# Rotary attention: the stacks go through a DRAM tensor, the exponentials take 512 columns over a ring of three banks

## Time and profile before

| what | value |
| --- | --- |
| median of three runs | 1877.64 us (1874.15 to 1880.1) |
| profiled execution, its own time | 1876.44 us |
| its span | 1874.5 us |
| TensorE, VectorE, ScalarE, Pool busy in the span | 1550.0, 1112.4, 860.0, 471.5 us |
| TensorE's first and last score matmul with the stacks as inputs | 603.3 and 761.0 us from the start |
| TensorE waiting for the transfer of maxima rows, once, in the waits between 640 and 690 us | 8.4 us |
| transfer rate between 578 and 603 us, mean | 69 GB/s |
| best slices in 560 to 690 us (40 slices) | 130 and 143 GB/s |
| ScalarE, copy of 128 by 512 float32 from PSUM | 0.58 us |

### The profile page before, as it was taken

The page is one execution under the profiler, slowest core; times in us unless marked ns, Lnnn a source line. Parts: engine busy times, 40 slices in busy tenths (PEclk is TensorE's granted clock), DMA queues, the critical chain, the costliest instruction groups (busy, mean ns, idle before and its releaser), DMA issues. The chain is left out here.

```text
span 1874.5 us, 28964 instructions
## 1 busy us (share of the span) xinstructions
PE 1550.0 (83%) x10825; PEld 1034.8 (55%) x10825; DVE 1112.4 (59%) x1928; ACT 860.0 (46%) x1725; POOL 471.5 (25%) x590
## 2 busy tenths in 40 slices
PE   6649999999885779589988699999971899999835
PEld 4337777777772333334446577777741455555523
DVE  5868888894424767422222324343349788888876
ACT  3335654564441445300010144344411899999744
POOL 1699998998505310000000000000003000000000
PEclk8869999998777889789999899999976555555567
DMA  3221233322103320022223301001010000000010
GB/s 104 63 62 29 58 74 80 74 67 57 29 7 51 44 47 3 1 91 86 97 69 112 106 21 33 29 27 33 15 57 0 1 1 1 0 0 0 1 50 23
DMA packets 88873, 79.79 MB, mean 43 GB/s; under 512 B 57311, under 2 KB 71775, under 8 KB 88559
## 3 DMA queue, kind: packets, MB, share of 16 engines
q1 hardware_dynamic: 88271, 78.07, 15.8%
q10 hardware_dynamic: 504, 0.41, 0.2%
HBM read 64.43 MB, written 7.47 MB: 38 GB/s over the span
## 5 line engine op out<-in xcount | busy, mean ns | idle before, releaser
L426 POOL TENSOR_TENSOR a_x_blocks<-a_x_blocks,a_xt_blocks 64x31 f32<-64x31 f32 (+15 forms) x248 | 197.2, 795 | 19.4
L421 POOL TENSOR_TENSOR a_xt_blocks<-a_l_blocks,a_x_blocks 64x31 f32<-64x31 f32 (+15 forms) x248 | 176.4, 711 | 61.9 <-DMA a_l_blocks<-delta_blocks 42.1
L2581 DVE TENSOR_REDUCE e_top<-psum 128x1 f32<-128x1024 f32 x128 | 156.5, 1223 | 29.9 <-PE psum L2390 27.2
L1903 PE MATMUL psum<-c_xw,c_w_qkv 128*128 128x512 f32 x384 | 166.8, 597 | 3.0 <-DVE c_xw L1973 3.0
L2400 PEld LDWEIGHTS psum<-ident_bf,e_e_big 128*128 128x128 bf16 x1024 | 98.8, 141 | 123.9 <-DVE e_e_big L2590 115.0
L2341 POOL MEMSET e_q_int<- 128x2048 bf16 x1 | 1.8, 1804 | 613.5 <-SPq L2337 613.5
L2482 ACT ACTIVATE e_e<-psum,e_bias,e_q_scale 128x1024 f32<-128x1024 f32 x128 | 155.4, 1214 | 1.5 <-DVE e_bias L2585 1.4
L2400 PE MATMUL psum<-ident_bf,e_e_big 128*128 128x128 bf16 x1024 | 132.5, 311 | 13.4 <-DVE e_e_big L2590 11.5
L2390 PE MATMUL psum<-e_k_t,e_q_t 48*128 48x512 bf16 x256 | 131.7, 617 | 7.7 <-ACT e_e L2482 6.6
L2489 ACT COPY e_e_t<-psum 128x1024 bf16<-128x1024 bf16 x128 | 129.6, 1013 | 17.6 <-PE psum L2400 13.1
L1903 PEld LDWEIGHTS psum<-c_xw,c_w_qkv 128*128 128x128 f32 x384 | 73.5, 192 | 96.3 <-issue 92.5
(11 more groups left out here) (419 smaller groups left out, 3221.1 us busy)
## 6 DMA issues: line engine op xcount, KB each, us to landing
a_alpha<-delta_alpha SPq DMA_DIRECT2D x16, 512.0 KB, 5.1
c_mix<-expert_weights SPq DMA_DIRECT2D x16, 512.0 KB, 4.0
c_aw<-expert_weights SPq DMA_DIRECT2D x16, 512.0 KB, 3.8
c_w_qkv<-in_expert_qkv SPq DMA_DIRECT2D x16, 384.0 KB, 4.4
d_w_qkv<-in_heads_qkvo SPq DMA_DIRECT2D x16, 384.0 KB, 3.3
b_stack<-b_parts SPq DMA_DIRECT2D x90, 64.0 KB
a_w_qk<-in_delta_heads SPq DMA_DIRECT2D x8, 256.0 KB, 3.7
a_w_v<-in_delta_heads SPq DMA_DIRECT2D x8, 256.0 KB, 5.9
```

Of the source, the lines that this page charges most:

```text
L421: gp.tensor_tensor(outer[here, 0:below, 0:j + 1], l_blocks[here, j, j + 1:].unsqueeze(2).broadcast_to([LANES, below, j + 1]), x_blocks[her ...
L426: gp.tensor_tensor(x_blocks[here, j + 1:, 0:j + 1], x_blocks[here, j + 1:, 0:j + 1], outer[here, 0:below, 0:j + 1], ALU.subtract).then_inc ...
L1903: mm = nc.tensor.matmul(bank[2 * kind + half][:], w_slot[p][:, kind, ct, :], xw[p][:, ct, cols(half)], start=False, stop=True, skip_group_ ...
L2581: vec.tensor_reduce(top[u % 2][:], psum[:, 2 * (u % 2) * BANK:(2 * (u % 2) + 2) * BANK], AX.X, ALU.max).then_inc(top_ready, 1)
```

```diff
-def rotary_cross_attention(core, loads):
+def rotary_cross_attention(core, loads, stack_dram):
@@ -1159,12 +1160,13 @@
     Q_PARTS, K_PARTS = (0, 0, 0, 1, 1, 2), (0, 1, 2, 0, 1, 0)
     ROWS = len(Q_PARTS) * D
     ALL_ROWS = ROWS + 2
-    LOADS = 16 * 2 * len(Q_PARTS)
+    PUTS, LOADS = 16 * 3, 16 * 2
     STEPS = 8
     AHEAD = 12
     UNITS = STEPS * B
     VROW = 4 * 136
     psum, bank = core.psum, core.bank
+    ST_BANKS = (4, 5, 7)
     MIX = 6
     with ExitStack() as ctx:
         def sb(name, shape, dt=F32):
@@ -1200,8 +1202,9 @@
             sem(n) for n in ("cleared", "signed", "ones_in", "bias_made", "bias_ready"))
         q_made, k_made, v_made, q_read, k_read, v_read, k_turned = (
             sem(n) for n in ("q_made", "k_made", "v_made", "q_read", "k_read", "v_read", "k_turned"))
-        rotated, high_done, rest_done, mid_done, low_done, stack_in = (
-            two(n) for n in ("rotated", "high_done", "rest_done", "mid_done", "low_done", "stack_in"))
+        rotated, high_done, rest_done, mid_done, low_done, put_in = (
+            two(n) for n in ("rotated", "high_done", "rest_done", "mid_done", "low_done", "put_in"))
+        stack_in = [[sem(f"stack{j}_{p}_in") for p in range(PAIRS)] for j in range(2)]
         s_made, top_ready, top_high, top_low, top_turned, neg_kept, rows_in, st_made, exp_done, mixed = (
             sem(n) for n in ("s_made", "top_ready", "top_high", "top_low", "top_turned", "neg_kept", "rows_in",
                              "st_made", "exp_done", "mixed"))
@@ -1227,23 +1230,34 @@
         def over_pair(i):
             return enc[:, i, :].unsqueeze(1).broadcast_to([128, 2, P])
 
-        def send(eng, j, p, half, part):
-
-            for r, which in enumerate((Q_PARTS, K_PARTS)[j]):
-                if which == part:
-                    at = lower(half) + r * D
-                    eng.dma_start(stack[j][at:at + D, p].rearrange("d i b q -> d i (b q)"),
-                                  parts[j][64 * half:64 * (half + 1), part, :]).then_inc(stack_in[j], 16)
-
         with nc.Block() as block:
 
             @block.sync
             def _(sp):
-                def send_all(j, p, halves):
+                def put(j, p):
+
+
+                    if p > 1:
+                        sp.wait_ge(stack_in[j][p - 2], LOADS)
                     for part, done in enumerate((high_done, mid_done, low_done)):
                         sp.wait_ge(done[j], p + 1)
-                        for half in halves:
-                            send(sp, j, p, half, part)
+                        if j == 0:
+                            first = Q_PARTS.index(part)
+                            n = Q_PARTS.count(part)
+                            rows = parts[j][:, part, :].unsqueeze(1).broadcast_to([128, n, WIDE])
+                        else:
+                            n = part + 1
+                            first = (5, 3, 0)[part]
+                            rows = parts[j][:, 0:n, :]
+                        sp.dma_start(stack_dram[j, p % 2, first:first + n].rearrange("r q c -> q r c"), rows
+                                     ).then_inc(put_in[j], 16)
+
+                def load_stack(j, p):
+                    sp.wait_ge(put_in[j], PUTS * (p + 1))
+                    for half in range(2):
+                        at = lower(half)
+                        sp.dma_start(stack[j][at:at + ROWS, p].rearrange("k i b q -> k (i b q)"),
+                                     stack_dram[j, p % 2, :, 64 * half:64 * (half + 1)].rearrange("r (d i) c -> r d (i c)", d=D)).then_inc(stack_in[j][p], 16)
 
                 def send_rows(b):
                     sp.wait_ge(neg_kept, b + 1)
@@ -1258,15 +1272,17 @@
                     at = lower(half) + ROWS
                     sp.dma_start(stack[1][at:at + 2].rearrange("k a i b q -> k (a i) (b q)"),
                                  ones_bf[:].unsqueeze(1).broadcast_to([2, PAIRS * HALF, WIDE])).then_inc(ones_in, 16)
-                send_all(1, 0, (0, 1))
-                send_all(0, 0, (0,))
-                send_all(1, 1, (0, 1))
-                send_all(0, 1, (0, 1))
+                for p in range(2):
+                    for j in (1, 0):
+                        put(j, p)
+                    for j in (1, 0):
+                        load_stack(j, p)
                 for b in range(1, B):
                     send_rows(b)
                     if b < 3:
-                        send_all(1, b + 1, (0, 1))
-                        send_all(0, b + 1, (0, 1))
+                        for j in (1, 0):
+                            put(j, b + 1)
+                            load_stack(j, b + 1)
 
             @block.gpsimd
             def _(pool):
@@ -1285,7 +1301,7 @@
 
                 def split(j, p):
                     pool.wait_ge(rotated[j], p + 1)
-                    pool.wait_ge(stack_in[j], LOADS * p)
+                    pool.wait_ge(put_in[j], PUTS * p)
                     gp.tensor_copy(parts[j][:, 0, :], rot[j][:]).then_inc(high_done[j], 1)
                     split_rest(j, p)
                     pool.wait_ge(rest_done[j], p + 1)
@@ -1342,7 +1358,7 @@
                     p = b // 2
                     if k % (2 * STEPS) == 0:
                         for j in range(2):
-                            pe.wait_ge(stack_in[j], LOADS * (p + 1))
+                            pe.wait_ge(stack_in[j][p], LOADS)
                     if k == 1:
                         pe.wait_ge(bias_ready, 1)
                     if k > 1:
@@ -1379,10 +1395,10 @@
                     if s == 0:
                         pe.wait_ge(ones_in, 32)
                     if s > 0:
-                        pe.wait_ge(exp_done, s)
+                        pe.wait_ge(exp_done, 2 * s - 1)
                     for m in range(PT):
                         for half in range(2):
-                            at, dst = lower(half), 4 + half
+                            at, dst = lower(half), ST_BANKS[(2 * s + half) % 3]
                             mm = nc.tensor.matmul(bank[dst][:, m * P:(m + 1) * P],
                                                   stack[1][at:at + ALL_ROWS, p, i, b % 2, m * 128:(m + 1) * 128],
                                                   stack[0][at:at + ALL_ROWS, p, i, b % 2, :], start=True, stop=True)
@@ -1392,7 +1408,7 @@
 
                     b, j = n // 4, n % 4
                     if m == 0:
-                        pe.wait_ge(exp_done, 2 * n + 2)
+                        pe.wait_ge(exp_done, 4 * n + 4)
                         if j == 0:
                             pe.wait_ge(v_read, b // 2 + 1)
                             if b > 0:
@@ -1514,12 +1530,11 @@
                     nc.scalar.activation(neg_top[:], core.bank_bf(2 * turn_slot(b))[0:64, 0:128], ACT.Copy,
                                          scale=-1.0).then_inc(neg_kept, 1)
 
-                def exps(s):
-                    act.wait_ge(st_made, s + 1)
-                    if s > 3:
-                        act.wait_ge(mixed, 2 * ((s - 4) // 2) + 2)
-                    first = 2 * s % 8
-                    nc.scalar.activation(probs[:, first:first + 2].rearrange("p h m q -> p (h m q)"), two_banks(2),
+                def exps(n):
+                    act.wait_ge(st_made, n // 2 + 1)
+                    if n > 7:
+                        act.wait_ge(mixed, 2 * ((n - 8) // 4) + 2)
+                    nc.scalar.activation(probs[:, n % 8].rearrange("p m q -> p (m q)"), bank[ST_BANKS[n % 3]],
                                          ACT.Exp, scale=SCALE).then_inc(exp_done, 1)
 
                 def keep_mix(b):
@@ -1536,9 +1551,6 @@
                 high(0)
                 entry.odd_on_scalar(act, 5)
                 mid(0)
-                for part, done in enumerate((high_done, mid_done, low_done)):
-                    act.wait_ge(done[0], 1)
-                    send(act, 0, 0, 1, part)
                 entry.odd_on_scalar(act, 7)
                 keep_v(0)
                 keep_k(1)
@@ -1558,7 +1570,8 @@
                     b, u = s // STEPS, s % STEPS
                     if u == 2 and b > 0:
                         keep_mix(b - 1)
-                    exps(s)
+                    for n in range(2):
+                        exps(2 * s + n)
                     if u == 4 and b + 1 < B:
                         keep_neg(b + 1)
                 keep_mix(B - 1)
@@ -2908,6 +2921,7 @@
 
     delta_alpha = nc.dram_tensor("delta_alpha", [16 * B, S], F32).ap()
     delta_blocks = nc.dram_tensor("delta_blocks", [2, 3, 64, 1024], F32).ap()
+    rotary_stack = nc.dram_tensor("rotary_stack", [2, 2, 6, 128, 512], BF16).ap()
     expert_weights = nc.dram_tensor("expert_weights", [16, N], F32).ap()
     with ExitStack() as ctx:
         core = Core(nc, ctx)
@@ -2922,7 +2936,7 @@
             gated_delta(core, d["delta_heads"], d["delta_small"], d["delta_bias"], d["delta_rms"], delta_alpha, delta_blocks,
                         rotary, entered_by("n0", normalize=False))
```

(2 more changed lines are left out.)

## The result

The kernel takes 1888.33 us after the change (median, 1886.24 to 1894.29), 1874.15 us before in the runs of the same set; the ratio is 1.0073 with a 95% interval of 1.0048 to 1.0097. It became slower by 0.7%, some 14 us; the interval reaches from 9 to 18 us. The profiled execution after took 1886.24 us, with a span of 1884.5 us, 10.0 us more than before.

What follows compares the result with a forecast made beforehand. The prediction took TensorE's wait for the first stacks and, in the loop, the exponential followed by TensorE's refill to bound the stage. Gains of 5 + 8 + 2 = 15 us gave 1863 us, range 1846 to 1877.

Steps and rivals of the forecast that it cites:

- The chain before the first scores bounds the start: Before the loop: TensorE sits idle 10.18 us until the stacks of the first pair have landed.
- They come 5 us earlier: At the first scores: three stores and two loads replacing twelve issues bring them about 5 us earlier.
- the loads have long lines: Loads of the stacks from DRAM: said only to have long lines, with no time given.
- the third step: Sync queue before the rows of batch 2: ten issues, two waits for stores, freed hardly sooner, 2 us gained.
- Three banks turn the step over to TensorE's own work, some 1.4 us; 8 us gained: Loop: TensorE refills while ScalarE works; 0.1 us gained in about 50 steps, 0.25 in the last twelve: 8 us.
- Ten issues with two waits free the queue hardly sooner; 2 us gained on the rows of batch 2: Sync queue: the rows of batch 2 wait behind 15.67 us of issues, TensorE 8.4 us; the change gains 2 us.
- The strongest way to end slower: Stores no faster than 70 GB/s hold sync queue, making batch 2 and 3 rows some 10 us late: 1884 us.
- All ways to end slower together: Whole kernel: chance of ending slower 0.14, beside faster 0.70 and same 0.16.

Runs made afterwards that it cites:

- The ring alone: Exponentials of 512 columns over three banks, stacks sent as before, against the kernel before the change: 1877.93 us, ratio 0.9999 (0.9979 to 1.0019).

## Why the kernel became slower, and where the prediction went wrong

The main cause: each load of a stack from DRAM was described by 6 groups of 8 lines of 8 KB, and ran on 6 of the 16 DMA engines, at a busy share of 0.38 and 112 GB/s. What the same queue issued later came late behind it: the stores of the next stack, and the small rows of maxima that TensorE needs to begin a batch. It takes both, the slow load and the common queue: mending either one gave the loss back. With the same bytes counted by 48 lines in one dimension, in the same partitions, share and rate of the loads rose to 1.07, that is all 16 engines, and 184 GB/s and the kernel took 1867.35 us instead of 1888.33, 0.9959 of before (0.9944 to 0.9974) instead of 1.0073. With the loads left slow and only the rows of two batches sent by ScalarE's queue, it took 1872.22 us, 0.9981 of before (0.9958 to 1.0005).

The Trainium skill states, in DMA: Bandwidth & Descriptors, under why a DMA increments its semaphore by 16, that a transfer is split over the largest number of engines up to 16 that divides the slowest dimension of both sides. The traces agree: 6 groups into 48 partitions gave a share of 0.38, a slowest dimension of 48 on both sides gave 1.07, and a source of 16 into 128 partitions 1.01.

The prediction was 1863 us (1846 to 1877), faster with a chance of 0.70; measured were 1888.33. Step by step:

- *The chain before the first scores bounds the start.* Right: TensorE waited for the stacks before and after. *They come 5 us earlier*: they came 0.7 us earlier, 0.5 of it from the stage's own start. The stores were put at 6 to 10 us for a stack; alone, a stack's three stores landed 4.65 us after the first issue. The load was not priced at all: "the loads have long lines" stood in place of a number. This is the term that failed first: the load was put at nothing, and at the 112 GB/s measured, 768 KB take 7 us and the two stacks of the first pair 14 us, which ate what the quicker stores and ScalarE's freed time had won. That cost the forecast gain; the loss came from the third step.
- *Three banks turn the step over to TensorE's own work, some 1.4 us; 8 us gained.* This held only in the steps without scores, which shrank from 1.51 to 1.33 us (0.18 us and not 0.25). In all others TensorE's own work was 1.55 us a step and not 1.4, for which no row was given: its four groups of matmuls followed without a gap after the change and before it. So the exponential and the refill after it were not what set the length of these steps, though their cycle of 1.51 us, as the steps without scores show it, came close. The sum also counted 0.1 us a step where 1.55 less 1.4 gives 0.15. The ring alone, with the stacks sent as before, gave 0.9999 of before (0.9979 to 1.0019). The last two batches, where most of these steps lie, came out 1.3 us shorter.
- *Ten issues with two waits free the queue hardly sooner; 2 us gained on the rows of batch 2.* This step failed worst, and it made the kernel slower: the loads stand in this queue as well, and here too they were put at nothing. The rows of batch 2 were issued 21.9 us after those of batch 1, against 18.4 before, and then waited behind a load; the rows of batch 3, in time before, came late as well. The wait for rows grew from one of 8.4 us to 22.0 us in all, and the stretches with these waits and the one after them lost 13.9 us, also because behind the second wait, which the kernel before did not have, TensorE's granted clock was 0.50 (1.2 GHz) between 694 and 698 us. Sent by ScalarE's queue instead, the rows of these two batches brought the kernel to 1872.22 us, 0.9981 of before (0.9958 to 1.0005), with loads as slow as ever.
- *The strongest way to end slower* named the right place, rows of batches 2 and 3 some 10 us late each, and 1884 us; its cause, stores no faster than 70 GB/s, was not what happened. Stores ran at 203 GB/s in a stretch with gaps; the loads were slow. Its time came near by luck. It put the queue's hold at 28 us for each pair, where 1.5 MB at 70 GB/s give 22; from one batch's rows to the next were 21.9 and 25.0 us. All ways to end slower together had a chance of 0.14.

Reading 1 KB instead of 8 KB at a time, in the same 6 groups, left the kernel at 1887.56 us and the share at 0.40: the number of lines and their length do not matter here, their outermost count does. That the stacks cost the time and not the exponentials is shown from both sides: with the exponentials in halves alone the ratio was 0.9999, and with the stacks through DRAM alone the kernel took 1885.52 us, 1.0050 of before (1.0033 to 1.0067).

Not settled: how much of the remaining wait of 12.3 us for the first stacks, with all engines at work, comes from the trip through DRAM itself.

## What to carry to other kernels

Before a transfer is priced by its bytes and lines, look at the outermost dimension of both its sides, and then at the busy share of the DMA engines in a stretch where it runs alone: a share of 0.38 with packets of 8 KB, and of 0.40 with packets of 1 KB, meant here that ten engines stood idle. A queue that carried bulk and a few urgent bytes made the urgent ones late, so price the bulk by what stands behind it. And before a ring of buffers is credited with the wait that it removes, add up the work of the engine that ends that wait: here it filled the step by itself.

## What the runs showed of the hardware that was not expected

Each busy DMA engine moved less when more of them read lines of 8 KB from DRAM: 112 GB/s at a share of 0.38 are 18 GB/s for each busy engine; with all 16 busy, 184 GB/s into 48 partitions and 220 into 128 are 11.5 and 14 GB/s. So 16 engines in place of 6 brought a factor of 1.6 to 2.0 and not 2.7. The stores of 1 KB lines, at 203 GB/s and a share of 0.60 between 579.5 and 584 us, made 21 GB/s for each busy engine.
